# Attention stage of a gated cross-attention block: placement of side statistics, of the first batch's projections, of the last division and of the last row store

**Profiler page.** How to read it: one execution, slowest core, us unless ns; L and a number is a source line. 1 busy time by engine, 2 the same in 40 slices (tenths; PEclk the granted TensorE clock), 3 DMA queues, 4 the chain that set the end, 5 groups by cost and what they waited for, 6 DMA issues and landing times. The chain is left out here.

```text
span 3341.6 us, 71801 instructions
## 1 busy us (share of the span) xinstructions
PE 2976.5 (89%) x27712; PEld 1668.5 (50%) x27713; DVE 1432.0 (43%) x3200; ACT 960.0 (29%) x2602; POOL 815.7 (24%) x771
## 2 busy tenths in 40 slices
PE   7999999988999999999999999999999975008698
PEld 4666666664444444444444444468666644007454
DVE  4666666672233332223333222355222246985311
ACT  3555555552111111111111111121122246472111
POOL 2011011000222222222322222243344422004243
PEclk9999999998999999999999999999999988558699
DMA  6000000012000000000000000041222253005143
GB/s 227 22 22 19 21 23 23 23 39 100 24 17 23 17 23 16 23 17 24 17 18 22 16 24 17 23 183 49 43 44 46 46 153 109 6 0 200 46 115 71
DMA packets 78156, 163.10 MB, mean 49 GB/s; under 512 B 11786, under 2 KB 51466, under 8 KB 72938
## 3 DMA queue, kind: packets, MB, share of 16 engines
q1 hardware_dynamic: 53258, 103.52, 9.9%
q0 software_dynamic: 21504, 40.67, 5.5%
q10 hardware_dynamic: 3184, 15.86, 1.3%
HBM read 119.63 MB, written 40.37 MB: 48 GB/s over the span
## 5 line engine op out<-in xcount | busy, mean ns | idle before, releaser
L1038 PE MATMUL gru_ps_rz<-whh,scratch 128*32 128x512 f32 x6400 | 707.4, 594 | 0.0
L846 POOL TENSOR_TENSOR scratch<-scratch 128x1024 f32<-128x1024 f32 (+3 forms) x246 | 369.5, 1527 | 818.5 <-DVE stat L860 655.9
L1038 PEld LDWEIGHTS gru_ps_rz<-whh,scratch 128*32 128x32 f32 x6400 | 197.7, 110 | 452.1 <-issue 452.1
L1043 PE MATMUL gru_ps_n<-whh,scratch 128*32 128x256 f32 x6400 | 363.7, 379 | 0.0
L967 DVE TENSOR_TENSOR scratch<-scratch,state 128x256 f32<-128x256 f32 x100 | 52.6, 526 | 661.1 <-ACT scratch L996 661.1
L412 ACT ACTIVATE att_probs<-att_score,att_neg_max 100x361 f32<-100x361 f32 x512 | 261.7, 567 | 129.2 <-DVE att_neg_max L504 129.1
L1043 PEld LDWEIGHTS gru_ps_n<-whh,scratch 128*32 128x32 f32 x6400 | 207.9, 110 | 180.1 <-issue 59.8
L693 PE MATMUL att_turned<-ident,att_probs 100*121 100x100 f32 x1536 | 271.8, 290 | 20.4 <-ACT att_probs L412 14.4
L693 PEld LDWEIGHTS att_turned<-ident,att_probs 100*121 100x121 f32 x1536 | 213.6, 188 | 150.8 <-issue 108.3
L504 DVE TENSOR_REDUCE att_neg_max<-att_score 100x1 f32<-100x361 f32 x512 | 251.7, 525 | 54.5 <-PE att_score L685 53.7
L996 ACT ACTIVATE scratch<-gru_ps_rz 128x512 f32<-128x512 f32 x100 | 59.7, 597 | 720.3 <-PE gru_ps_rz L1038 720.3
(11 more groups left out here) (391 smaller groups left out, 4398.1 us busy)
## 6 DMA issues: line engine op xcount, KB each, us to landing
table<-in_w SPq DMA_DIRECT2D x16, 1024.0 KB, 7.0
states<-state SPq DMA_DIRECT2D x100, 128.0 KB
scratch<-states SPq DMA_DIRECT2D x25, 512.0 KB, 3.6
whh<-in_whhT POOLq DMA_DIRECT2D x8, 1536.0 KB, 19.8
att_c_in<-in_ctxT SPq DMA_DIRECT2D x32, 363.0 KB, 3.0
dist_ctx<-in_ctxT SPq DMA_DIRECT2D x32, 363.0 KB, 4.8
align_ctx<-in_ctx_rows SPq DMA_DIRECT2D x32, 363.0 KB
whh<-in_guT ACTq DMA_DIRECT2D x8, 1024.0 KB, 12.2
```

The source lines that it names most:

```text
L846: done = nc.gpsimd.tensor_tensor(last.prod[:, row:row + rows, :], a, b, ALU.mult)
L1038: last = nc.tensor.matmul(ps_rz[quarter(q), :], stateT[c % 2][:, quarter(c // 2)], rz_columns(whh, c, q), start=False, stop=(c == GC - 1))
L1043: last = nc.tensor.matmul(ps_n[quarter(q), 0:GQ], stateT[c % 2][:, quarter(c // 2)], n_columns(whh, c, q), start=(c == 0), stop=(c == GC - 1))
```

**Timings so far.**

| | us |
|---|---|
| median of 3 runs (3344.34, 3351.90, 3353.39) | 3351.9 |
| the profiled execution's own time | 3343.17 |
| its span, first to last instruction | 3341.6 |
| PE busy | 2976.5 (89%) |
| DVE busy | 1432.0 (43%) |
| ACT busy | 960.0 (29%) |
| POOL busy | 815.7 (24%) |
| mean granted TensorE clock, share of full | 0.945 |
| first statistics | 0 to 11.7 |
| attention | 11.7 to 756.2 |
| rows turned, first state | 756.2 to 773.3 |
| GRU and all that follows | from 773.3 |

**Reference program.**

```python
def _layernorm(x, axis=-1, eps=1e-05):
    m = jnp.mean(x, axis=axis, keepdims=True)
    v = jnp.var(x, axis=axis, keepdims=True)
    return (x - m) / jnp.sqrt(v + eps)

# x (32, 100, 256), ctx_1024 (32, 361, 256), 16 heads of 16
x = x + tanh(g_xattn[0]) * attention(layernorm(x), ctx_1024, ctx_1024, Wq, bq, Wk, bk, Wv, bv, Wo, bo)
x = x + tanh(g_ffn[0]) * gru_routed_mixture(layernorm(x), ...)      # first state: mean over the rows @ ctx_w.T + ctx_b
x = x + tanh(g_xattn[1]) * dtw_alignment(ctx_1024, layernorm(x))
x = x + tanh(g_ffn[1]) * capacity_moe(layernorm(x), ...)

def attention(query, key, value, ...):
    q = (query @ Wq.T + bq).reshape(B, -1, HEADS, HEAD_DIM)   # keys and values the same way
    scores = jnp.einsum('bqhd,bkhd->bhqk', q, k) * scale
    attn = jax.nn.softmax(scores, axis=-1)
    out = jnp.einsum('bhqk,bkhd->bqhd', attn, v).reshape(B, -1, DIM)
    return out @ Wo.T + bo
```

**Patch.**

1. Statistics of the other batches: groups of 4 instead of 5, in turns 0 to 5. Two `bn_stats` at h = 5 and two at h = 9, aggregation at 13, taken at h = 1 of the next turn.
2. `ROOTS` goes from head 6 to head 10 (both root passes), the inversion in turn 6 from head 14 to 15.
3. First batch: the two halves of the keys go to the banks `turned[0]` and `turned[1]`, the three parts of the values to `misc`, `outs` and `turned[0]`; PE's waits between them go. DVE takes each of the first three maxima ahead of a part of the values. PE waits for all three parts ahead of turn 0.
4. Behind the turns: ACT copies out ahead of the roots; DVE divides ahead of inverting and normalizing; only row 30 waits for the store of row 30, which has its own semaphore.
5. The last row's store is issued by SP instead of POOL. Row 31 is normalized when that one has landed.
6. `cb` and `gate` are loaded early in attention (SP, behind the other rows of x). The store of the last 8 normalized rows is issued when `wih` has landed, and no block's end waits for it; `gru` waits for it on SP between the load of `we` and those of the shared weights. `shared_w` and `scratch` change places in the memory.

```diff
-EARLY, AT_ONCE = 24, 5
-AT_ROOT = 1 + -(-(B - FIRST) // AT_ONCE)
+EARLY, AT_ONCE = 24, 4
+AT_ROOT = (B - FIRST) // AT_ONCE
...
-        ROOTS = 6
+        ROOTS = 10
...
+        first_values = [misc, outs, turned[0]]
...
+            for tile, source in late:
+                sp.dma_start(tile, source).then_inc(late_in, 16)
             with sp.Fori(1, B // 2) as i:
...
+            sp.wait_ge(x1_kept, B)
+            sp.dma_start(x_rows[:, B - 1, :], rows[:, B - 1, :]).then_inc(stored[3], 16)
...
             pipelined(pool, B, turn_of)
-            store(B - 1, 1)
...
             for g in range(KT):
-                keys_out(0, 0, g)
+                keys_out(0, 0, g, turned[g])
...
+            att_out(B - 1)
             roots(EARLY, B - 1, 2)
-            att_out(B - 1)
             attnT_out(B - 1)
...
             for m in range(3):
-                values_out(0, 0, m)
-            for h in range(3):
-                maximum(0, 0, h)
+                maximum(0, 0, m)
+                values_out(0, 0, m, first_values[m])
...
-                    if isinstance(b, int) and 1 <= b < AT_ROOT and h == 2:
-                        input_statistics(b - 1)
-                    if isinstance(b, int) and 1 <= b < AT_ROOT and h == 6:
-                        input_aggregates(b - 1)
-                    if isinstance(b, int) and 1 <= b < AT_ROOT and h == 10:
+                    if isinstance(b, int) and 1 <= b <= AT_ROOT and h == 1:
                         take_input_statistics(b - 1)
-                    if isinstance(b, int) and b == AT_ROOT and h == 14:
+                    if isinstance(b, int) and b < AT_ROOT and h in (5, 9):
+                        input_statistics(b, h // 9)
+                    if isinstance(b, int) and b < AT_ROOT and h == 13:
+                        input_aggregates(b)
+                    if isinstance(b, int) and b == AT_ROOT and h == 15:
                         invert_input_roots()
...
             add_eps(EARLY, B - 1)
+            divide(B - 1)
             invert(EARLY, B - 1, 2)
-            for b in range(EARLY, EARLY + 2):
-                normalize_output(b, 2, 16 * (B // 2), 16 * (B // 2 - 1))
-            divide(B - 1)
-            for b in range(EARLY + 2, B - 1):
-                normalize_output(b, 2, 16 * (B // 2), 16 * (B // 2 - 1))
+            for b in range(EARLY, B - 2):
+                normalize_output(b, 2, 16 * (B // 2 - 1), 16 * (B // 2 - 1))
+            dve.wait_ge(stored[2], 16)
+            normalize_output(B - 2, 2, 16 * (B // 2 - 1), 16 * (B // 2 - 1))
...
             project_queries()
-            pe.wait_ge(q_copied, 1)
-            project_keys(0, 0)
-            pe.wait_ge(k_ready, 1)
-            project_keys(0, 1)
-            pe.wait_ge(k_ready, KT)
+            for g in range(KT):
+                project_keys(0, g, turned[g])
             scores(0, 0, 0)
             for m in range(3):
-                at_least(pe, v_ready, m)
-                project_values(0, m)
+                project_values(0, m, first_values[m])
+            pe.wait_ge(v_ready, 3)
...
             sp.dma_start(wc[:], wcT).then_inc(wc_in, 16)
-            for q in range(4):
-                sp.dma_start(cb[32 * q:32 * q + 32, :], ctx_b[q * GQ:(q + 1) * GQ].partition_broadcast(32)).then_inc(cb_in, 16)
-            sp.dma_start(gate[:, :], g_ffn.partition_broadcast(P)).then_inc(gate_in, 16)
             sp.wait_ge(last_ready, 1)
+            sp.wait_ge(wih_in, 16)
             sp.dma_start(h_rows[:, EARLY:B, :], rows[:, EARLY:B, :]).then_inc(h_stored, 16)
-            sp.wait_ge(h_stored, 16 * (EARLY // 8 + 1))
...
             sp.dma_start(we[:], weT).then_inc(we_in, 16)
+            sp.wait_ge(h_stored, 16 * (EARLY // 8 + 1))
             for tile, source in shared_sources:
                 sp.dma_start(tile, source).then_inc(last.shared_in, 16)
```

More of the change, by code:

```diff
@@ L112, in normalized_rows_out @@
 def normalized_rows_out(nc, rows, mean_var, rstd, x1_stored, h_rows, h_stored, cleared_rows, hT, ident, wih, wihT, wih_in,
-                        wcT, ctx_b, state, gate, g_ffn):
+                        wcT, cb, late_in, state, gate):
     BANKS = 8
@@ L382, in store, with store_behind_loop @@
                 pool.dma_start(x_rows[:, bass.ds(b, 1), :].rearrange("s a d -> s (a d)"), rows_of(b)).then_inc(stored[u], 16)
+            def store_behind_loop(b):
+                pool.wait_ge(x1_kept, b + 1)
+                pool.dma_start(x_rows[:, b, :], rows[:, b, :]).then_inc(stored[2], 16)
             def mask_queries(b, u):
@@ L397, in turn_of @@
                     mask_queries(b + 1, 1 - u)
-                if not first:
+                if last:
+                    store_behind_loop(b - 1)
+                elif not first:
                     store(b - 1, 1 - u)
@@ L538, in some_of, with input_statistics @@
             def some_of(n):
-                return range(FIRST + AT_ONCE * n, min(FIRST + AT_ONCE * n + AT_ONCE, B))
-            def input_statistics(n):
-                dve.wait_ge(x_aggregated, (some_of(n)[0] - FIRST))
-                for b in some_of(n):
+                return range(FIRST + AT_ONCE * n, FIRST + AT_ONCE * n + AT_ONCE)
+            def input_statistics(n, half):
+                at_least(dve, x_aggregated, AT_ONCE * n)
+                for b in some_of(n)[AT_ONCE // 2 * half:AT_ONCE // 2 * (half + 1)]:
                     dve.wait_ge(others_in[(b - FIRST) // 8], 16)
@@ L554, in take_input_statistics @@
             def take_input_statistics(n):
-                some, count = slice(some_of(n)[0], some_of(n)[-1] + 1), len(some_of(n))
-                dve.wait_ge(x_aggregated, some_of(n)[-1] + 1 - FIRST)
-                nc.vector.tensor_copy(mean[:, some], x_mean_var[:, 0:count, 0]).then_inc(x_taken, 1)
-                nc.vector.tensor_scalar(rstd[:, some], x_mean_var[:, 0:count, 1], LN_EPS, None, ALU.add).then_inc(x_taken, 1)
+                some = slice(some_of(n)[0], some_of(n)[-1] + 1)
+                dve.wait_ge(x_aggregated, AT_ONCE * n + AT_ONCE)
+                nc.vector.tensor_copy(mean[:, some], x_mean_var[:, :, 0]).then_inc(x_taken, 1)
+                nc.vector.tensor_scalar(rstd[:, some], x_mean_var[:, :, 1], LN_EPS, None, ALU.add).then_inc(x_taken, 1)
             def invert_input_roots():
@@ L861, in sum_group, with gru @@
                             last.prod[:, 0:rows, :], AX.X, ALU.add).then_inc(last.prod_used, 1)
-def gru(nc, whh, whh_in, wih, wih_in, hT, weT, states, stat, ident, last, room, shared_w, shared_sources, h):
+def gru(nc, whh, whh_in, wih, wih_in, h_stored, hT, weT, states, stat, ident, last, room, shared_w, shared_sources, h):
     with ExitStack() as ctx:
@@ L2616, in build @@
         cleared_rows = ctx.enter_context(nc.semaphore("cleared_rows"))
-        x1_stored = [ctx.enter_context(nc.semaphore(f"x1_stored{u}")) for u in range(2)]
+        late_in = ctx.enter_context(nc.semaphore("late_in"))
+        x1_stored = [ctx.enter_context(nc.semaphore(f"x1_stored{u}")) for u in range(4)]
         h_stored = ctx.enter_context(nc.semaphore("h_stored"))
@@ L2633, in build @@
                     rstd = sb(first, "rstd_x", [S, B], side="right")
+                    cb = sb(first, "cb", [P, GQ], side="right")
+                    late = [(cb[32 * q:32 * q + 32, :], ctx_b[q * GQ:(q + 1) * GQ].partition_broadcast(32)) for q in range(4)]
+                    late.append((gate[:, :], g_ffn.partition_broadcast(P)))
                     with ExitStack() as attending:
@@ L2662, in build @@
                                   (shared_w[:, KT * 2 * FF:], dnT[:, EXPERTS].rearrange("p k n -> p (k n)"))]
-                gru(nc, whh, whh_in, wih, wih_in, hT, weT, states, stat, ident, last, room[:, 4 * GD:], shared_w, shared_sources, h)
+                gru(nc, whh, whh_in, wih, wih_in, h_stored, hT, weT, states, stat, ident, last, room[:, 4 * GD:], shared_w, shared_sources, h)
                 inputs.close()
```

38 lines of the change are left out of this document (18 added, 20 removed).

**Outcome.** The kernel now needs 1.0% less time.

| | before | after |
|---|---|---|
| median, us | 3348.12 (4 runs, 3343.97 to 3353.39) | 3309.76 (4 runs, 3306.53 to 3311.10) |
| ratio, 95% interval | | 0.9897, 0.988 to 0.9914 |
| profiled execution's own time, span | 3343.17, 3341.6 | 3311.1, 3309.5 |

The account below looks back on a forecast made before the run. Attention was taken to be bound by a PE, DVE and ACT loop plus PE's clock falling after stalls, with stragglers at block starts. 11.5 + 4.2 + 10.0 + 1.4 + 3.2 + 1.8 = 32.1, from mean 3348.2 to 3316; range 3303 to 3330.

Parts of the forecast that it names:

- second rival: Attention turns: stalls only move and the clock still falls in some; gain 24, or 21, time 3326; chance 0.10.
- Statistics: Attention turns 1 to 5: moved statistics pairs are hidden, five turns take 109.3, saving 11.5; bounds 8.8 and 13.3.
- goes into each of turns 1 to 5: DVE at head 13: the aggregation isn't hidden and adds 0.35 to each of these turns.
- Roots: Turns 6 and 25: shorter PE gap, near 1.2 for 2.28, mostly keeps the clock up; saves 4.2, bounds 0 and 6.5.
- First batch: Attention's start: without waits PE's clock rises at 19.8, turn 0 starts 8.3 sooner and runs 1.7 shorter; gain 10.0.
- the bound without a rise: First batch: PE stays at half clock, turn 0 starts at 31.3; gain 3.1.
- Behind the turns: After attention's turns: division starts at 745.6 instead of 747.00, all to the last output 1.4 sooner; bounds 0 and 1.4.
- last store: Block's end after the last output: POOL's drain no longer holds the next block; gain 3.2, bounds 0 and 3.5.
- rows turned: Block ahead of the GRU: takes 14.0 instead of 17.1, gain 3.1; net 1.8 after the charge for `we`.
- The load of `we`: GRU's start: the store ahead in SP's queue delays it to 6 to 6.6 after the start; 1.3 charged.
- The total: Whole kernel: gains sum to 32.1, giving 3316 from the mean of 3348.2; added bounds 11.4 to 38.5.
- The slower rival: GRU: moved `scratch` serves operands slower in each of 100 steps; at 0.5 a step the time is 3366; chance 0.02.

Follow-up runs that it names:

- stats_in_loop: Changed kernel with the other batches' statistics back in the loop, a whole group of 4 at head 2, in turns 0 to 5: median 3323.89, ratio 0.9939.
- the two later profiles of before: Kernel before rerun unedited, 3345.59, and kernel before with 60 and 16 idle PE transposes ahead of its first batch, median 3342.49, ratio 0.9996.
- first_waits: Changed kernel with PE's old waits between the first batch's keys and values put back, in separate banks: median 3320.88, ratio 0.9931.
- roots_at_6: Changed kernel with both root passes back at head 6: median 3315.92, ratio 0.9919.
- we_first: Changed kernel with the store of the last 8 normalized rows issued behind the load of `we` instead of ahead: median 3303.08, ratio 0.9873.
- pool_later: Changed kernel with POOL's clearing of v and probs held back until DVE has normalized the first batch: median 3311.84, ratio 0.9908.
- two_moves: Changed kernel with the last 8 rows' store behind the load of `we` and POOL's clearing behind the first normalization: 3303.47, ratio 0.9882.
- two_moves_warm: Changed kernel with the store behind `we`, POOL's clearing later, and 60 and 16 idle PE transposes ahead of the first batch: 3302.12, ratio 0.9886.

**Why the prediction was right.**

- **What bounds it.** The loop and the clock: right. `stats_in_loop` shows both parts, 0.9 per turn for the stall, 2.7 more when the clock falls. The "stalls of about 2 us" of the second rival were DVE's burst; PE was idle for 0.98.
- **Statistics.** 11.5 forecast, 13.3 measured, the upper bound (21.3 and 16.9 against the two later profiles of before). The step that failed: the aggregation "goes into each of turns 1 to 5". It is hidden.
- **Roots.** 4.2 forecast, between 0.8 with two falls and 5.4 with none; 6.0 measured. No fall came in any of the profiles with head 10; the delay was 1.5, not 1.85. Against the two later profiles of before, whose turn 6 had no fall, it is 3.2. By the two delays that the prediction gives (2.15 and 1.85) its 0.8 comes to 0.6.
- **First batch.** 10.0 forecast and measured, the mechanism shown by `first_waits`, the exact number by luck. The queries came 1.4 later and the rise in the keys 0.7 later than assumed; turn 0 started 7.7 sooner, not 8.3, and 2.3 more was gained from there to turn 1, not 1.7. Profiles of one kernel differ here by as much: turn 1's normalization comes at 48.45 and 47.34 after, at 56.55 to 58.48 before. Two readings were off without weight: a mean clock of 0.81 from 776 to 778 puts the rise at 776.8, not 777.2, and the bound without a rise is 34.58 - 31.3 = 3.3, not 3.1.
- **Behind the turns, last store, rows turned.** 1.4, 3.3 and 2.9, as forecast within 0.2. No run takes back the early loads of `cb` and `gate` or the unawaited store; the 2.9 rests on the passage, 14.0 to 14.7 in the profiles that have all of part 6 and 17.0 to 17.1 in those of before.
- **The load of `we`.** Charged 1.3, measured 5.6: the largest miss. The mechanism was the one named, a store ahead of the load in SP's queue. The term that was mis-sized is the store: "such a store took 3 us on a free queue". In the kernel before, the store of this size that was issued at 739.67 with SP's queue free ended at 745.6, so it took 6.0. Its window is 739.6 to 746, the first line has the busy tenths in 40 slices, and q1 is SP's queue, with 100 packets of 8 KB and 10 small ones:
```profile
DMA  0000092947737436574967796359513321110000
q1 hardware_dynamic: 110, 0.82, 40.1%
h_store<-rows_x SPq DMA_DIRECT2D x1, 800.0 KB
```
In the kernel after, the store was issued at 734.97 and SP's next transfers, which wait for it, at 741.28. `we` landed at 744.74, 9.0 behind its issue, not 4.9 as before or 6 to 6.6 as forecast. The term that was left out is the clock that falls in the wait, 1.5. It comes by chance: in `roots_at_6` it didn't fall there, and the passage took 16.7. `we_first` removes both. The last 0.9, the later rise ahead of the wait, isn't the change's: `we_first` still has it (13.7 for 12.9), and the later profiles of before had 14.3, so that against them the order in the queue costs 4.1 to 4.5. The Trainium skill (DMA: Bandwidth & Descriptors, "Queues, rings and completion order") says that an engine takes its descriptors in ring order. The trace agrees, the store's end coming 3.5 ahead of the load's, and the 10 small packets fit the ten engines that the prediction counted.
- **The total.** The terms' errors (+1.8, +1.8, -4.3, and 0.6 from the other turns) cancel in the sum, which is luck. The median fell by 38.4 because the kernel before is 5 slower on the median than in the profile that I used, which the prediction had taken as a spread of unknown cause. Its place is shown for attention and for the GRU's start. Behind 2200 the two later profiles of before move by another 5 against the first, one each way, and the cause there stays open.
- **The slower rival.** The GRU's steps are as before: 14.27 from one step to the next (760.60 to 774.87), as in the kernel before (778.35 to 792.62), and from the second step to the hundredth it is 1399.9 in both, so moving `scratch` costs nothing.

**What to carry to other kernels.**

In a loop that is bound by latency between engines, put side work into the slot where its engine waits anyway, and count a stall twice: once for itself and once for the clock that PE can lose in it, for some microseconds and by chance. A stall of that kind also shows as spread between runs, so a profile of one execution misprices it. A block's end waits for the slowest drain, so look at which queue issues last; and when a store is made asynchronous, check what is behind it in the same queue, because the next block's first load may be.

**What the hardware did that I had not expected.**

- **A POOL operation holds a DVE operation.** At attention's start DVE normalizes the first batch (0.40 elsewhere) beside POOL's two clearings of 1.4 each. It took 1.48 or 2.79, one clearing or both, by chance: 1.48 in the first profile of before, 2.79 in this one of after, and 0.41 when POOL began later (`pool_later`), where the next DVE operation was held instead. Behind 1.48 the next DVE operation takes 1.45, behind 2.79 it takes 0.33:
```profile
12.06 2.69 POOL L369 MEMSET att_v<- 121x1536 f32 x2 [7.97 <-POOLq L66]
12.10 2.79 DVE L109 TENSOR_SCALAR att_xn<-rows_x,mean_x,rstd_x 100x256 f32<-100x256 f32 x1 [0.54 <-PEq L66]
14.82 0.33 DVE L589 TENSOR_SCALAR att_bo_gated<-att_bo_gated,att_gate 128x256 f32<-128x256 f32 x1
```
- **POOL's drain of a block waits for its transfers.** It took 3.99 behind a store of 100 KB in all four profiles that have it, and ended 2.0 after the landing in the first of before (755.98 for 754.02); what fills these 2.0 stays open. Behind the load of `wih` it took 13.46 there and ended with the landing, at 770.3. SP's drain took 0.22 with such a store just issued.
- **The clock can fall in turn 0.** It took 20.14 or 20.15 in six profiles of the new first batch, but 21.44 in `we_first`, 24.53 and 24.62 in `pool_later` and `two_moves`, and 24.78 with the statistics in the loop. Idle transposes ahead went with the full clock again (`two_moves_warm`, 20.15); one profile of each doesn't show that they were the cause.
